# Graph attention on one core: the mask products and the adjacency products of both value parts are summed in PSUM, and heads alternate between the two halves of PSUM

### What does this kernel compute?

```python
h = relu(layernorm(x))
seq = (h @ W_seq).reshape(2048, 16, 32)              # 16 heads of 32
score1 = einsum('nhd,d->hn', seq, a1)                # of the query
score2 = einsum('nhd,d->hn', seq, a2)                # of the key
scores = leaky_relu(score1[:, :, None] + score2[:, None, :], 0.2)
attn = softmax(scores + (1 - adj) * -65500)          # over the keys
hidden = einsum('hij,jhd->ihd', attn, seq).reshape(2048, 512)
x = x + elu(hidden @ W_out + b_out)
# second layer: quantised h @ weight_q, relu, quantised, adj @ that; x = x + it
```

### What does the change do?

The order of the four value columns' blocks becomes high of the first set, high of the second, low of the first, low of the second. A key and query tile now has three matmuls of 66 columns: the mask with the high parts into columns 0 to 66, the mask with the low parts into the same columns, and the adjacency with high and low of the second set (two runs of 33 columns, 66 apart) into columns 33 to 99. A query tile takes 99 columns of PSUM, four tiles a bank, so that a head has half of PSUM and heads alternate between the halves. `evacuate` is gone: `combine` reads PSUM itself, with one reduction that adds the two 33-column sums of the second set, one product for the first set and one for the second, for all 16 query tiles of a head at once (for the last head in two halves). TensorE waits once a head, for the head two before. The waits that follow the loop are renumbered to match.

```diff
     UG = NT // JG
     SLOTS = 2
     BODY = 4
-    NB = 8
-    QB = NT // NB
+    HALF = 4
+    QB = NT // HALF
     HB = 8
     LB = 8
     NP = NT // 2
...
         outs = s1flat[:, 0:4 * D].rearrange("p (b n) -> p b n", b=4)
 
 
-        bank = [ctx.enter_context(nc.psum_tensor(f"bank{i}", [P, 512], F32)) for i in range(8)]
+        psum = ctx.enter_context(nc.psum_tensor("bank", [P, 8, 512], F32))
+        bank = [psum[:, i, :] for i in range(8)]
+        accs = [psum[:, HALF * f:HALF * (f + 1), :].rearrange("p k (q n) -> p (k q) n", q=QB) for f in range(2)]
         bank16 = [b[:].bitcast(F16).rearrange("p (t n) -> p t n", t=8) for b in bank]
 
 
...
         def heads_of(row):
             return row.rearrange("p (h d) -> p h d", h=H)
 
-        values = vparts[:].rearrange("p b t (a l c) -> p b a l t c", a=2, l=2)
+        values = vparts[:].rearrange("p b t (l a c) -> p b a l t c", a=2, l=2)
+        vlow = vparts[:].rearrange("p b t (l a c) -> p b t l a c", a=2, l=2)
 
         block = ctx.enter_context(nc.Block())
 
...
             scale_factors()
 
 
-            dve.sem_inc(evac_done, NB)
+            dve.sem_inc(evac_done, 2)
 
             def wout_peak():
 
...
                 dve.tensor_tensor(masksw[:, h % SLOTS, tiles], masksw[:, h % SLOTS, tiles], adjTw[:, tiles],
                                   ALU.bitwise_and).then_inc(masks_ready, 1)
 
-            def evacuate(h, b):
-
-                if b < NB - 1:
-                    dve.wait_ge(bank_full, h * (NB - 1) + b + 1)
-                else:
-                    dve.wait_ge(mask_free, (h + 1) * UG)
-                dve.tensor_reduce(sums[:, h % 2, QB * b:QB * (b + 1)].rearrange("p q a c -> p (q a) c"),
-                                  bank[b][:, 0:QB * HC].rearrange("p (k l c) -> p k c l", k=QB * 2, l=2),
-                                  AX_X, ALU.add).then_inc(evac_done, 1)
-
             combines = [0]
 
             def combine(h, tiles):
...
                 n = combines[0]
                 count = tiles.stop - tiles.start
                 part = sums[:, h % 2, tiles]
-                dve.wait_ge(evac_done, NB + h * NB + tiles.stop // QB)
-                dve.tensor_tensor(part, part, uvals[:, tiles, h, :].unsqueeze(3).to_broadcast([P, count, 2, C]), ALU.mult
-                                  ).then_inc(comb_mul, 1)
+                if tiles.stop < NT:
+                    dve.wait_ge(bank_full, h + 1)
+                else:
+                    dve.wait_ge(mask_free, (h + 1) * UG)
+                acc = accs[h % 2][:, tiles]
+                dve.tensor_reduce(part[:, :, 1, :], acc[:, :, C:3 * C].rearrange("p t (l c) -> p t c l", l=2),
+                                  AX_X, ALU.add).then_inc(low_added, 1)
+                dve.tensor_tensor(part[:, :, 0, :], acc[:, :, 0:C],
+                                  uvals[:, tiles, h, 0].unsqueeze(2).to_broadcast([P, count, C]), ALU.mult
+                                  ).then_inc(evac_done, 1)
+                dve.wait_ge(low_added, n)
+                dve.tensor_tensor(part[:, :, 1, :], part[:, :, 1, :],
+                                  uvals[:, tiles, h, 1].unsqueeze(2).to_broadcast([P, count, C]), ALU.mult).then_inc(comb_mul, 1)
                 dve.wait_ge(comb_mul, n)
+                dve.wait_ge(evac_done, 2 + n)
                 dve.tensor_tensor(comb[:, tiles], part[:, :, 0, :], part[:, :, 1, :], ALU.add).then_inc(comb_add, 1)
                 dve.wait_ge(comb_add, n)
                 dve.reciprocal(rden[:, tiles], comb[:, tiles, DH]).then_inc(rden_done, 1)
...
                         stage_values(0, slice(MOST, NT))
                         dve.wait_ge(adjT_lo, NP)
                         dve.wait_ge(adjT_hi, NP)
-                    if h and g >= 2:
-                        for b in (4 * g - 8, 4 * g - 7):
-                            evacuate(h - 1, b)
                     adjacency(h, g)
-                    if h and g >= 2:
-                        for b in (4 * g - 6, 4 * g - 5):
-                            evacuate(h - 1, b)
                     if h and g == 0:
                         stage_values(h, slice(0, NT))
                 if h:
...
                     wout_low()
                 if h == 13:
                     quantise_weights()
-            for b in range(NB):
-                evacuate(H - 1, b)
-                if b == NB // 2 - 1:
-                    combine(H - 1, slice(0, NT // 2))
+            combine(H - 1, slice(0, NT // 2))
             combine(H - 1, slice(NT // 2, NT))
 
 
...
                         pe.wait_ge(masks_ready, head * UG + (g + 1))
                         if g == 0:
                             pe.wait_ge(staged, head + 1)
-                        for b in range(NB):
-                            if g == 0:
-                                pe.wait_ge(evac_done, head * NB + (b + 1))
-                            if g == 0 or b == 0:
-                                settled(pe)
-                            for q in range(QB):
-                                tile = slice((b * QB + q) * P, (b * QB + q + 1) * P)
-                                for key in range(g * JG, (g + 1) * JG):
-                                    pe.matmul(bank[b][:, q * HC:(q + 1) * HC], masks[:, j % SLOTS, key, tile],
-                                              vparts[:, j % 2, key, :], start=key == 0 and q == 0, stop=False,
-                                              skip_group_check=True)
-
-                                    ins = pe.matmul(bank[b][:, q * HC + 2 * C:(q + 1) * HC], adjT8[:, key, tile],
-                                                    vparts[:, j % 2, key, 2 * C:HC], start=False, stop=key == NT - 1,
-                                                    skip_group_check=True)
-                            if g == UG - 1 and b < NB - 1:
+                            pe.wait_ge(evac_done, head + 1)
+                        settled(pe)
+                        for q in range(NT):
+                            tile = slice(q * P, (q + 1) * P)
+                            acc = accs[j % 2][:, q]
+                            for key in range(g * JG, (g + 1) * JG):
+                                for half in range(2):
+                                    pe.matmul(acc[:, 0:2 * C], masks[:, j % SLOTS, key, tile],
+                                              vparts[:, j % 2, key, 2 * C * half:2 * C * (half + 1)],
+                                              start=key == 0 and q % QB == 0 and half == 0, stop=False, skip_group_check=True)
+
+                                ins = pe.matmul(acc[:, C:3 * C], adjT8[:, key, tile], vlow[:, j % 2, key, :, 1, :],
+                                                start=False, stop=key == NT - 1, skip_group_check=True)
+                            if g == UG - 1 and q == NT // 2 - 1:
                                 ins.then_inc(bank_full, 1)
                         ins.then_inc(mask_free, 1)
 
```

More of the change, by code:

```diff
@@ L73, in gat_block_kernel @@
     ACT_OF = [[3, 3, 3, 2], [3, 3, 3, 3]]
-    assert N % (4 * P) == 0 and NT == 16 and H % BODY == 0 and NT == NB * QB
+    assert N % (4 * P) == 0 and NT == 16 and H % BODY == 0 and NT == HALF * QB
     def act_tiles(h, g):
@@ L223, in gat_block_kernel @@
             "staged mask_free act_masks masks_made masks_ready")
-        bank_full, evac_done, comb_mul, comb_add, rden_done, r_free, gate, x1_loaded, hid_high, hid_low = sems(
-            "bank_full evac_done comb_mul comb_add rden_done r_free gate x1_loaded hid_high hid_low")
+        bank_full, evac_done, comb_mul, low_added, comb_add, rden_done, r_free, gate, x1_loaded, hid_high, hid_low = sems(
+            "bank_full evac_done comb_mul low_added comb_add rden_done r_free gate x1_loaded hid_high hid_low")
         hidp_ready, hidT_ready, zsum_ready, z_ready, e_ready, r_ready, x1_ready, cbn_done, cstats_ready, cve = sems(
@@ L1125, in _ @@
                     if u < 2:
-                        pe.wait_ge(evac_done, H * NB + 5 + u)
+                        pe.wait_ge(evac_done, H + 2)
                     else:
@@ L1135, in _ @@
                     if u < 2:
-                        pe.wait_ge(evac_done, H * NB + 1 + u)
+                        pe.wait_ge(evac_done, H + 1)
                     else:
@@ L1148, in _ @@
                     if u < 2:
-                        pe.wait_ge(evac_done, H * NB + 7 + u)
+                        pe.wait_ge(evac_done, H + 3)
                     else:
@@ L1158, in _ @@
                     if u < 2:
-                        pe.wait_ge(evac_done, H * NB + 3 + u)
+                        pe.wait_ge(evac_done, H + 1)
                     else:
```

### What did one profiled run look like?

How to read it: one execution, slowest core, us unless ns; L and a number is a source line. 1 busy time by engine, 2 the same in 40 slices (tenths; PEclk the granted TensorE clock), 3 DMA queues, 4 the chain that set the end, 5 groups by cost and what they waited for, 6 DMA issues and landing times.

```text
span 642.8 us, 21312 instructions
## 1 busy us (share of the span) xinstructions
PE 572.9 (89%) x9526; PEld 478.6 (74%) x9526; DVE 527.8 (82%) x680; ACT 490.4 (76%) x381; POOL 84.0 (13%) x159
## 2 busy tenths in 40 slices
PE   3899959798898999799899999899798889999997
PEld 2566539687898998799899999899798544444443
DVE  4788857999999999979999999989992589995321
ACT  2889999999999999798999999988500468886000
POOL 3543020000000000000005000000000355441000
PEclk9799989899999999899999999899999889999999
DMA  8978540110110221110110110110015000000212
GB/s 298 383 295 291 188 144 12 58 69 17 54 67 4 69 75 60 67 48 23 69 43 29 69 66 5 68 47 24 2 56 210 2 0 2 2 2 1 112 68 82
DMA packets 16383, 51.14 MB, mean 80 GB/s; under 512 B 5152, under 2 KB 5408, under 8 KB 13216
## 3 DMA queue, kind: packets, MB, share of 16 engines
q1 hardware_dynamic: 15904, 49.70, 21.1%
q10 hardware_dynamic: 384, 0.00, 0.0%
HBM read 45.36 MB, written 4.33 MB: 77 GB/s over the span
## 4 chain that ended last, share of the span: by engine, by line
PE 36%; DVE 28%; ACT 27%; issue 6%; DMA 2%; POOL 1%; DVEq 0%; ACTq 0%; POOLq 0%
ACT region L529 25%; PE bank L1096 10%; PE bank L1113 8%; DVE region L835 8%; PE bank L1009 6%; DVE region L827 5%; PE bank L1100 5%; DVE sums L844 3%; DVE vparts L973 2%; DVE region L941 1%; DVE lnst L943 1%; DVE region L953 1%; PE bank L1031 1%; PE bank L1164 1%; DVE sums L857 1%
## 5 line engine op out<-in xcount | busy, mean ns | idle before, releaser
L1096 PE MATMUL bank<-vparts,region 128*128 128x132 f16 x4096 | 372.4, 223 | 41.4 <-DVE sums L844 26.4
L1096 PEld LDWEIGHTS bank<-vparts,region 128*128 128x128 fp8e4 x4096 | 367.8, 97 | 44.8 <-issue 44.8
L1100 PE MATMUL bank<-vparts,adjT 128*128 128x66 f16 x4096 | 371.7, 193 | 0.7 <-issue 0.7
L1100 PEld LDWEIGHTS bank<-vparts,adjT 128*128 128x128 fp8e4 x4096 | 366.2, 98 | 0.8 <-issue 0.8
L529 ACT ACTIVATE region<-s1row,sharps 128x2048 fp8e4<-128x2048 f32 x184 | 349.6, 1993 | 16.9 <-DMA s1row<-s_rows 13.8
L835 DVE TENSOR_TENSOR region<-region,adjT 128x2048 uint32<-128x2048 uint32 x64 | 146.4, 2288 | 10.4 <-ACT region L529 9.3
L827 DVE TENSOR_SCALAR region<-s1row,negs 128x2048 uint8<-128x2048 f32 x72 | 91.5, 1281 | 0.0
L844 DVE TENSOR_REDUCE sums<-bank 128x132 f32<-128x264 f32 x128 | 49.6, 425 | 23.2 <-PE bank L1100 23.2
L1113 PE MATMUL bank<-region,adjT 128*128 128x512 f16 x256 | 56.1, 379 | 0.0
L1113 PEld LDWEIGHTS bank<-region,adjT 128*128 128x128 fp8e4 x256 | 25.0, 98 | 30.2
L1164 PE MATMUL bank<-wout,region 128*128 128x512 f16 x192 | 46.1, 391 | 0.0
(11 more groups left out here) (139 smaller groups left out, 502.7 us busy)
## 6 DMA issues: line engine op xcount, KB each, us to landing
region<-in_adj SPq DMA_DIRECT2D x8, 2048.0 KB, 9.6
s1row<-s_rows SPq DMA_DIRECT2D x16, 1024.0 KB, 4.7
s1row<-in_x SPq DMA_DIRECT2D x4, 1024.0 KB, 7.4
region<-in_x SPq DMA_DIRECT2D x4, 1024.0 KB, 10.4
out_x<-s1row SPq DMA_DIRECT2D x16, 256.0 KB, 2.0
region<-in_L_gnn_W_seq SPq DMA_DIRECT2D x1, 1024.0 KB, 5.4
vparts<-in_L_gnn_W_out SPq DMA_DIRECT2D x1, 1024.0 KB, 11.8
vparts<-in_L_gnn_weight SPq DMA_DIRECT2D x1, 1024.0 KB, 5.1
```

The lines of the kernel that those rows point to most:

```text
L1096: pe.matmul(bank[b][:, q * HC:(q + 1) * HC], masks[:, j % SLOTS, key, tile], vparts[:, j % 2, key, :], start=key == 0 and q == 0, stop=Fal ...
L1100: ins = pe.matmul(bank[b][:, q * HC + 2 * C:(q + 1) * HC], adjT8[:, key, tile], vparts[:, j % 2, key, 2 * C:HC], start=False, stop=key == ...
```

### How fast was the old version?

| what | value |
|---|---|
| time, median of 3 | 643.29 us (642.79 to 647.67) |
| profiled execution, its own time | 644.62 us |
| profiled execution, span | 642.8 us, granted TensorE clock 0.97 |
| TensorE matmuls, busy | 572.9 us (89%), 9526 instructions |
| VectorE, busy | 527.8 us (82%), 680 instructions |
| ScalarE, busy | 490.4 us (76%), 381 instructions |
| chain that ended last | PE 36%, DVE 28%, ACT 27%, issue 6%, DMA 2% |

### What happened to the run time?

The kernel now needs 1.9% more time.

The changed kernel takes 657.05 us (656.75 to 657.61, 4 runs); beside it the kernel before took 645.48 us. The ratio is 1.019, with a 95% interval of 1.014 to 1.024: slower by about 1.9%, where 628 us were predicted.

The account below looks back on a forecast made before the run. The tensor queue and vector engine were taken to share the attention loop's bound. From 643.3 us, plus 13 for third matmuls, minus 26.4 of evacuation waits and 2 of other idle time, it forecast 628 us, range 617 to 640.

Parts of the forecast that it names:

- 13 us for the matmuls: Attention loop, tensor queue: a third matmul per pair, same 198 columns, costs about 3.2 ns a pair, 13 us in all.
- 28.4 us of idle time: Tensor queue in the attention loop: 26.4 us of evacuation waits go, plus perhaps 2 of the other 15 us idle.
- the same 3 ns on top of its columns: Attention loop matmuls: 66- and 132-column ones each take 3 ns beyond their columns at 2.4 GHz.
- the way to the other side: Attention loop: three loads or split adjacency operand make each matmul 35 ns, not 31; about 665 us; slower by over 1% 0.10.
- 26.4 us of evacuation waits: Tensor queue between heads: idle time released by VectorE's evacuations, all taken away by the two halves of PSUM.
- VectorE's work: Vector engine in the attention loop: 1.5 us less a head, from about 23 to 21.7 us, under the tensor queue.

### Why was the prediction wrong?

**The main cause.** The change makes TensorE the only bound of the attention loop and gives it 25.5 us more work at full clock: 94.6 ns for a key and query tile where it took 88.4 ns, 4096 times. The waits that it removes are worth less than that: TensorE's stops in the loop fell by 12.9 us. With the third matmul taken back out of the changed kernel (128 columns in one, all else kept) it took 620.0 us, 4% under the kernel before; with nothing but the mask matmul split in two, the kernel before went from 643.7 to 666.1 us (one run).

The prediction fails in two terms of its sum. It had 13 us for the matmuls, which cost 25.5, and it took 28.4 us of idle time away, of which 12.9 went. A lower clock adds 3.1 us.

| term, in us of the loop | predicted | in the traces |
|---|---|---|
| third matmul, 198 columns as before | +13 | +20.3 (5.0 ns each) |
| right operand in two runs of 33 columns | 0 | +5.2 to 5.5 |
| stops of the tensor queue | -28.4 | -12.9 (34.3 to 21.4) |
| matmuls at half clock | 0 | +3.1 (7.0 to 10.1) |
| rest, not traced to a cause | 0 | about -2.6 |
| sum | -15 | +13.1 |

**A matmul's fixed cost was under-sized.** The prediction gave every matmul the same 3 ns on top of its columns, from starts rounded to 10 ns. The mean is right for the pair (88.4 ns, of which 82.5 for the columns), but it is not shared evenly: over all pairs of the kernel before, 1.7 ns fall behind the adjacency matmul and 4.2 behind the mask matmul. And no row of before has two matmuls of 66 columns with the same mask behind each other. Measured, the third matmul adds 5.0 ns and not 3.2. By the starts in the changed kernel the two mask matmuls take 31.0 and 33.5 ns, the adjacency one 30.0. What in the queue sets the differences is open. The Trainium skill ("TensorE: Matmul & The Clock Gate", section "Back-to-back issue gap") states N/2.4 + 2.5 ns as the isolated gap of a warm matmul; an estimate by it is 30.0 ns for 66 columns. Only the adjacency matmul's 30.0 ns agree; the mask matmuls are above it. The same section's sustained figure of about 81 ns for 128 columns does not hold here: with 128 and 66 columns two matmuls took 88.0 ns together.

**The split operand was priced at nothing** but for the way to the other side. Reading two runs of 33 columns, 66 apart, instead of 66 neighbours costs 1.35 ns for each three matmuls: with the operand in one run they took 93.2 ns together and the kernel 651.3 us (one run). So the rival named in the prediction, in which three weight loads or the split operand make every matmul take 35 ns and the kernel 665 us, was right in kind but too large: 31.5 ns on average. Its 665 us came near the measured time partly by luck: with the prediction's own 28.4 us of gain, 35 ns a matmul would have made about 682 us.

**26.4 us of evacuation waits were believed as labelled.** The prediction took away all the idle time that the trace puts down to VectorE's reading of the banks, 26.4 us in fifteen stops. That the halves of PSUM end the waits for a bank was right: none is left after. But three of the fifteen, 3.06, 3.05 and 3.00 us, stand exactly where the tensor queue's loop over four heads jumps back, and a change of banks can't remove a jump. With that loop unrolled the kernel before gained 7 us and these stops shrank to 0.4, 0.9 and 1.3 us. A releaser is inferred from the last semaphore event before the start; the reduction named ended just before by chance, while the one really needed, of bank 0, began 7.2 us before the queue went on. Equal lengths at equal distances in the program were the sign that could have been read beforehand.

**The jumps grew, by a collision.** VectorE, with less to do and in step with TensorE, finishes a head's masks just before TensorE ends the head before it. This starts the load of a score row (1 MB, 4.8 us), and at the jumps before heads 8 and 12 the tensor queue's fetch of 16 KB of instructions begins only when this load has ended: 2.76 us before TensorE goes on, like the fetch at a plain jump, but over 2.6 us into the stop. These stops took 5.4 and 5.9 us, not 3, and TensorE's clock was 1.2 GHz for the 5 to 6 us behind them. With the load held until TensorE had begun the next head they took 3.4 and 3.3 us, with 3.4 us at half clock behind the second and none behind the first, and the kernel 650.6 in place of 657.1 us. The Trainium skill ("Runtime: NRT & Kernel Launch", section "Instruction fetch mechanics") says that a taken branch out of the prefetched pages stops the engine until the target page has been fetched; the stops at every jump and their absence in the unrolled kernels agree. That such a fetch can be held back by another DMA it does not say; the runs here show it.

With the loop unrolled the changed kernel took 635.1 us and the kernel before 638.4 us (0.984 and 0.990 of the kernel before beside each, with intervals that overlap), and their loops 399.5 and 400.3 us. So without the jumps the matmuls' 25.5 us and the gain of the buffering about cancel; the 13 us of loss belong to the change together with its jumps, which stop TensorE for 15.0 us and let its clock fall.

**What was right.** VectorE's work fell as computed, by 94 instructions and 23 us (1.5 us a head) of busy time, and it stopped being on the path. That the halves of PSUM are a gain was right as well, but not its size: with two matmuls the kernel took 620.0 us, and with 6.8 us for the four columns that it leaves out, 627 us. The prediction without its 13 us for a third matmul comes to 615 us. Of the 12 us between them, 5.5 are the split operand, which that kernel still had; and where the prediction left 5.9 us of stops, 14.7 us were there, 9.4 of them at the jumps.

### What carries over to other kernels?

Count matmuls and not only columns: on a queue of short matmuls that is to become the bound, one more for the same columns cost 5.0 ns each here, and one split operand 1.35 ns more, over 4096 tiles 25.5 us together, where the buffering gained about 22 us (643.7 less 620.0, with 6.8 us for the four columns left out and without the 5.5 us of the split operand). Before a wait is counted as a gain, look at where it stands: stops of equal length at the ends of a loop's body may belong to the jump, whatever releaser the trace infers; unrolling the loop showed it here. When a change shifts the phase between engines, look at which transfers now stand before an instruction fetch.

### What did the runs show of the hardware?

- The tensor queue's jump back over a long body cost 3.0 to 3.7 us of standstill, and 5.4 to 6.2 us when a 1 MB load was on the DMA engines as the queue wanted its 16 KB of instructions. Body length made little difference: 2048 matmuls gave 3.0 to 3.1 us (3.0 to 3.3 with two matmuls in the changed kernel), 3072 gave 3.3 to 3.7.
- The instruction fetch waited for the load and was not slowed by it: at all four such jumps it began within 0.01 us of the end of the load's last packet and took 0.92 to 0.96 us. A load that began 1.2 us behind the fetch left the stop at 3.2 us. Straight code meets the same wait: in the unrolled changed kernel the stops of 1.38 and 1.50 us, at 211.5 and 279.5 us, have a fetch that began when a row load ended.
- A stop of 5.4 or 5.9 us was followed by 5 to 6 us at 1.2 GHz; of the two stops of 3.05 and 3.00 us before, the first was not followed by it and the second was, for 3.4 us. Unrolled, the changed kernel had 39 triples at half clock and not 139.
- Matmuls of 66 columns, each with a weight load of 128 columns of its own, took 30.0, 31.0 and 33.5 ns on average from start to start in the changed kernel. The last mask matmul in front of the adjacency matmul was the longest in every kernel of three.
